# Mixture-of-experts stage: the high half of the second pair of hidden blocks ahead of ScalarE's fifth Gelu

**Trace summary.** How to read it: one execution, slowest core, us unless ns; L and a number is a source line. 1 busy time by engine, 2 the same in 40 slices (tenths; PEclk the granted TensorE clock), 3 DMA queues, 4 the chain that set the end, 5 groups by cost and what they waited for, 6 DMA issues and landing times.

```text
span 1197.2 us, 32870 instructions
## 1 busy us (share of the span) xinstructions
PE 966.9 (81%) x12178; PEld 780.5 (65%) x12178; DVE 824.2 (69%) x1947; ACT 683.6 (57%) x1338; POOL 722.1 (60%) x811
## 2 busy tenths in 40 slices
PE   0459899999999974688967399964999999899995
PEld 0346766667777753535634288844888888888885
DVE  3997887788778747568767889945555555555553
ACT  2457888888888862165346388844444444444442
POOL 2988888867766741045413589846555665566563
PEclk9879999999999986689989599966999999999998
DMA  9286766787677763500011000105451135731141
GB/s 280 59 203 125 143 147 149 146 182 145 156 163 129 146 165 55 186 1 1 1 41 32 1 2 21 38 19 195 122 140 31 28 96 139 237 66 26 30 133 19
DMA packets 52117, 119.65 MB, mean 100 GB/s; under 512 B 7616, under 2 KB 30144, under 8 KB 51632
## 3 DMA queue, kind: packets, MB, share of 16 engines
q0 software_dynamic: 14144, 35.48, 20.4%
q1 hardware_dynamic: 35520, 80.71, 20.1%
q10 hardware_dynamic: 2352, 2.10, 0.5%
HBM read 212.54 MB, written 37.85 MB: 209 GB/s over the span
## 4 chain that ended last, share of the span: by engine, by line
PE 41%; DVE 22%; POOL 11%; issue 10%; ACT 8%; DMA 5%; DVEq 1%; SPq 0%; ACTq 0%; POOLq 0%
PE bank L2105 9%; PE bank L2119 7%; POOL PT L560 5%; PE bank L1784 5%; PE bank L1687 3%; DVE nmx L1177 2%; ACT EX L1393 2%; PE bank L1726 2%; PE bank L1764 2%; DVE h L1063 2%; DVE hf L1291 2%; ACT hm L1628 2%; PE bank L1935 2%; DVE PT L923 1%; PE bank L1719 1%
## 5 line engine op out<-in xcount | busy, mean ns | idle before, releaser
L1621 ACT ACTIVATE yg<-bank,bms 128x128 f32<-128x128 f32 x312 | 104.9, 361 | 127.3 <-PE bank L2105 106.5
L1296 DVE TENSOR_TENSOR hm<-hf,hm 128x256 f16<-128x256 f32 x156 | 69.1, 443 | 152.8 <-ACT hm L1628 152.4
L707 POOL DMA_INDIRECT out_x<-ys,sidx x39 | 62.8, 1610 | 111.6 <-DVE ys L1310 111.6
L2105 PE MATMUL bank<-xT,wm_even 128*128 128x128 f16 x1920 | 117.6, 221 | 14.0 <-DVE hf L1291 12.3
L2105 PEld LDWEIGHTS bank<-xT,wm_even 128*128 128x128 f16 x1920 | 111.0, 99 | 19.8 <-DVE hf L1291 14.5
L2105 PE MATMUL bank<-xT,wm_odd 128*128 128x128 f16 x1824 | 111.5, 221 | 14.1 <-DVE hf L1291 11.9
L2105 PEld LDWEIGHTS bank<-xT,wm_odd 128*128 128x128 f16 x1824 | 105.0, 99 | 19.4 <-DVE hf L1291 14.1
L1628 ACT ACTIVATE hm<-hf 128x256 f16<-128x256 f32 x156 | 64.5, 414 | 86.0 <-DVE hf L1291 86.0
L560 POOL TENSOR_TENSOR PT<-PT 128x512 f16<-128x512 f32 x64 | 72.2, 1151 | 63.6 <-ACT PT L1419 63.6
L1291 DVE SCALAR_TENSOR_TENSOR hf<-bank,bms,yg 128x128 f32<-128x128 f32 x312 | 94.1, 342 | 9.2 <-ACT yg L1621 9.0
L619 POOL TENSOR_TENSOR h<-h 128x512 f16<-128x512 f32 x32 | 40.5, 1279 | 83.6 <-DVE h L1063 82.2
(11 more groups left out here) (308 smaller groups left out, 2647.0 us busy)
## 6 DMA issues: line engine op xcount, KB each, us to landing
wm_even<-expert_weights SPq DMA_DIRECT2D x60, 1024.0 KB
wm_odd<-expert_weights SPq DMA_DIRECT2D x57, 1024.0 KB
expert_weights<-in_wcat POOLq DMA_DIRECT2D x16, 768.0 KB, 7.9
wsp<-expert_weights SPq DMA_DIRECT2D x16, 768.0 KB, 4.3
wsp<-in_wcat POOLq DMA_DIRECT2D x16, 768.0 KB, 10.4
expert_weights<-wsp SPq DMA_DIRECT2D x16, 768.0 KB, 3.3
Lst<-gate_tables SPq DMA_DIRECT2D x48, 68.0 KB, 5.8
gate_tables<-Lw SPq DMA_DIRECT2D x6, 512.0 KB, 3.3
```

What stands on the lines that cost most here:

```text
L707: nc.gpsimd.indirect_dma_start(out=a["out"], out_offset=bass.IndirectOffsetOnAxis(ap=sidx[:, t:t + 1], axis=0), in_=ys[:, t % 2, :], in_of ...
L1296: v.tensor_tensor(hm16[:, par, 1, c - 1:c + 1, :], hf[:, q % 2, :, :], hm16[:, par, 0, c - 1:c + 1, :], ALU.subtract).then_inc(m_hl, 1)
L1621: s.activation(yg[:, c % 4, :], bank[c % 4][:, 0:MT], ACT.Gelu, bias=bms[:, par, c:c + 1]).then_inc(m_g, 1)
L2105: ins = t.matmul(bank[c % 4][:, w * MT:(w + 1) * MT], wm16[par][:, wp, col:col + P], xT16[:, par, xp * KD + kk, :], start=(n == 0), stop=( ...
```

**Old kernel.**

| | us |
|---|---|
| median of 3 runs | 1198.27 |
| lowest, highest | 1196.78, 1199.34 |
| the profiled execution | 1199.1 |
| its span | 1197.2 |
| PE busy | 966.9 (81%) |
| DVE busy | 824.2 (69%) |
| POOL busy | 722.1 (60%) |
| ACT busy | 683.6 (57%) |

**Computes.**

```python
B, S, D, F, E, K = (4, 512, 256, 1024, 8, 2)
probs = jax.nn.softmax(jnp.einsum('bsd,ed->bse', x, router_w), axis=-1)
token_probs, probs_idx = jax.lax.top_k(probs, K)
gates = jnp.sum(token_probs[..., None] * jax.nn.one_hot(probs_idx, E, dtype=x.dtype), axis=-2)
...
def body(acc, params):
    w1w, w1b, w2w, w2b, wgw, wgb, g = params
    y = jax.nn.gelu(jnp.einsum('bsd,fd->bsf', x, wgw) + wgb, approximate=False)
    h = y * (jnp.einsum('bsd,fd->bsf', x, w1w) + w1b)
    out = jnp.einsum('bsf,df->bsd', h, w2w) + w2b
    return (acc + out * g[..., None], None)
```

**Change tried.** In each tile ScalarE's order was Gelu 0, 1, 2, high half 0, Gelu 3, 4, high half 1, Gelu 5, 6, high half 2, Gelu 7, high half 3. After the change high half 1 (of blocks 2 and 3) stands between Gelu 3 and Gelu 4, and so ahead of the wait for the fifth block (m_h) that Gelu 4 begins with. The other three high halves stay where they were. High half 1 itself waits for the product of block 3 (m_u).

```diff
             def expert_a(t, par, first):
                 ac.wait_ge(m_b, t + 1)
                 for c in range(FC):
+                    if c == FC // 2:
+                        hidden_high(t, par, 1)
                     ac.wait_ge(m_h, FC * t + c + 1)
                     if not (first and c < 4):
                         ac.wait_ge(m_u, FC * t + c - 3)
                     s.activation(yg[:, c % 4, :], bank[c % 4][:, 0:MT], ACT.Gelu, bias=bms[:, par, c:c + 1]).then_inc(m_g, 1)
-                    if c % 2 == 0 and c:
+                    if c in (2, 6):
                         hidden_high(t, par, c // 2 - 1)
                 hidden_high(t, par, 3)
```

**Effect.** The edit saved 2.8% of the run time.

| | before | after |
|---|---|---|
| median of 4 runs, us | 1198.69 | 1164.96 |
| lowest, highest us | 1196.78, 1199.34 | 1162.37, 1167.76 |
| profiled execution, us | 1199.1 | 1164.61 |
| its span, us | 1197.2 | 1162.8 |

The ratio is 0.9722, 95% interval 0.9696 to 0.9747: 33.7 us faster, where 23.5 us were forecast.

A forecast was written before the change was run, and what follows sets the result against it. TensorE was taken to bound the expert stage, nearly full. 24.2 us removed, less about 1 us and 1 us, plus perhaps 1 us, was put as 1198.3 - 23.5 = 1174.8 us; predicted 1175 us, range 1170 to 1181 us.

The forecast's parts named there:

- the wait lay in VectorE's queue: Expert stage: VectorE's subtraction waits for the high half, holding token copies, output and product 4; TensorE waits until 1009.69.
- the early high half costs ScalarE nothing: ScalarE's new early wait ends before the fifth block is full (1005.97 against 1007.06), so it delays no Gelu.
- the 24.2 us of shown idle time: TensorE's hidden matmuls idle 12.3 and 11.9 us for hf over 39 tiles, 0.62 us a tile; all removed.
- TensorE is busy until 1009.03, so only the 0.66 us of idle time is won: One tile: product 4 could permit restart about 1008.3, but TensorE's work caps the gain, with 0.7 us to spare.
- perhaps 1 us: Small gaps inside TensorE's hidden blocks, counted as a further gain of perhaps 1 us.
- The 2 us deducted: Taken off the gain: about 1 us at first and last tiles, 1 us of longer weight waits where the expert changes.
- the rival of a lower clock: Expert stage throttled once gaps close: a tenth of 357 us at half speed adds 36 us, 1210 us; slower chance 0.02.

**Why the prediction was right in its mechanism and wrong in its size.**

The main cause: in the kernel before, VectorE's subtraction for blocks 2 and 3 waited for a high half that ScalarE made only behind its fifth Gelu. The copies of the next tokens, the output and product 4 stood behind that subtraction, and only product 4 frees the bank that TensorE needs for the first block of the next tile. TensorE then lost 0.82 us at the first hidden block of the next tile and up to 0.13 us at its third, which waits for product 6. The change removes both: the period of a tile fell from 9.15 to 8.21 us, and the stage of 39 tiles became 37.2 us shorter. With ScalarE's order left as it was and only VectorE's subtraction moved behind product 4, the kernel took 1164.98 us against 1164.96 us with the change. So the freed VectorE queue is the whole gain that these times can show.

**That the wait lay in VectorE's queue and that the early high half costs ScalarE nothing: right.** The forecast put the high half ahead of the time at which TensorE fills the fifth block; in the kernel after it ran from 1005.31 to 1005.73 and the fifth Gelu, which waited for TensorE, started at 1007.29. Putting the high half one Gelu later instead, 0.67 us, made the kernel 1225.96 us, 24.8 us slower than the 1201.17 us measured beside it: the stage follows that high half one for one (37 x 0.67 = 24.8 us).

**That the 24.2 us of shown idle time go: right.** In the kernel after no hidden matmul waits for a product. With the change in the even tiles alone the kernel took 1181.33 us, and just the boundaries behind odd tiles kept their wait.

**The step that failed: "TensorE is busy until 1009.03, so only the 0.66 us of idle time is won".** That end was read from the duration of the matmul row. Without a stall the successor of 48 matmuls starts 2.68 us after them, not 2.84 us, so the time lost was 3.50 - 2.68 = 0.82 us. From start to start the 36 waits of the stage held 30.1 us where the matmul row shows 24.2: 5.9 us that the sum lacked. The row of weight loads came nearer: idle 0.83 us at the same place. The Trainium skill, Perfetto Trace Analysis, section "Tensor Engine Instruction (MATMUL, LD_WEIGHTS)", says that the end of a TensorE instruction in the profile is estimated and not observed. The traces agree: start-to-start and shown duration differ by 0.16 us. In TensorE: Matmul & The Clock Gate, section "Step-by-step: what each phase is for", the Trainium skill says that in a stream the drain of one matmul is hidden behind the next and that a lone one pays it; here the mean matmul shows 221 ns while 48 start within 2.68 us, 56 ns each.

**The term of "perhaps 1 us" for small gaps inside the blocks was mis-sized too: it was 3.9 us.** Product 6 of the tile before came 0.10 to 0.13 us late for the third block in 33 of 36 tiles. With products 6 and 7 moved ahead of a subtraction and nothing else changed, these stalls fell from 3.9 to 0.35 us and the kernel was 0.49% faster (interval 0.33 to 0.66%).

**The 2 us deducted, 1 us for the first and last tiles and 1 us for longer waits for weights, did not come.** TensorE's waits for weights fell from 3.0 to 1.8 us and the one for the last tile's low halves from 2.5 to 2.0 us, 1.7 us won. How much of that is due to the change is not shown, as the wait for the second tile's weights alone lay between 1.55 and 2.20 us in six traces of different kernels. The terms of the forecast also add up to 24.2 - 1 - 1 + 1 = 23.2 us and not to the 23.5 us that it took off; these 0.3 us do not matter beside the rest.

**The clock: the rival of a lower clock did not occur, but the clock has a part in the size.** TensorE's busy time went from 92.77 to 100.00 us in the same 100 us window, with a granted clock of 1.00 (2.4 GHz) both times. In the second tile, though, the kernel before ran at a granted clock of 0.50 (1.2 GHz) between 836 and 838 us, after TensorE had waited 2.20 us for weights, and its 48 matmuls took 4.15 us, where the kernel after took 2.67. These 1.5 us are not shown to come from the change: the kernel with only VectorE's subtraction moved, which is as fast, had the low clock there too (4.26 us), as had the one with the change in the even tiles alone (4.17 us); the two kernels with products 6 and 7 ahead and with the later high half, which kept the waits, did not have it (2.68 us each).

Counted from start to start, the stage then lost 30.1 us of waits for product 4, 3.9 us of stalls inside the blocks, 1.7 us of other waits and 1.5 us of low clock, together 37.2 us, as measured. Without the last term it is 35.7 us, 12 us more than forecast.

**What stays open:** in the profiled pair the stage began 2.8 us later after the change, though the program ahead of it is the same, and so the whole gained 34.4 us rather than 37.2. In six traces of different kernels it began between 822.5 and 826.1 us; a variation of this size is seen, its cause was not tried. Nor was the cause of the low clock in the second tile tried. It stood behind waits of 2.05, 2.17 and 2.20 us at the start of that tile, and there was none behind waits of 1.55, 1.79 and 1.83 us, but no run varied this wait alone.

**What to carry to other kernels.**

Read a TensorE stall from start to start against an undisturbed stretch of the same matmuls, or from the row of weight loads; the idle time before a matmul left out 0.16 us of each stall here and all of the 0.13 us stall inside a run of 48. When an engine's in-order queue holds an instruction that waits for another engine, count everything behind it: either side of the pair can be moved, and here both moves gave the same time. What the bounding engine loses is the whole prize, so size it by the period of the loop before adding up shown waits: here the matmul row was idle for 7.2 of 100 us, and the period of a tile fell from 9.15 to 8.21 us, by 10%. Before a difference between two traces is put down to the change, compare the granted clock in the stretches that differ; here 1.5 us of 37.2 were the clock.

**What the runs showed of the hardware that was not expected.**

A short stall at the start of a block can be invisible in the matmul row: in the kernel before the weight loader rested 0.12 us of 0.13 us at the third block while the matmul row of 48 read simply 2.97 us instead of 2.84. The mean granted clock of TensorE was 1.00 over 322 us of the expert stage with 317.69 us busy, as a window of the kernel after shows (length; PE, PEld, DVE, ACT and POOL busy; clock, DMA share, GB/s):

```profile
832.00:1154.00 322.00, 317.69 (x4710) 305.93 (x4708) 206.42 (x581) 161.25 (x465) 204.45 (x297) 1.00 0.41 106
```
